# Attention in loop turns of 24 groups, one accumulator hand-over per four tiles, put masks from ScalarE; node pass two blocks ahead

## The diff under test

In attention the loop body has 24 groups instead of 6. The put masks no longer come from TensorE products: ScalarE makes them out of a row of node numbers `iota_n` and a column of negated edge positions (a new table `neg_cols`, one more small load per group), as Abs(iota + bias) for each tile and then one Relu(1 - d) for four tiles. The products of four tiles go to one pair of PSUM banks (`out_ps`) and are added by one `add_bank`, where there were two halves with a buffer each. VectorE loads window starts four at a time. The calls of each engine's body are put in a new order. In `nodes_one` the sum of the replicas and the products with W1 and W2 are made for block s+2 inside the body of block s, with doubled buffers (four for x) and two instead of four banks for q, k, v; loads wait for the first sums rather than for the layer norm.

```diff
+PERIOD = (("q", 1, 2), ("q", 1, 3), ("pick", 2, 0), ("pick", 2, 1), ("attr", 2, 0), ("q", 2, 0), ("pick", 2, 2),
+          ("q", 2, 1), ("attr", 2, 1), ("pick", 2, 3))
+UNROLL = 24
...
-                def out_pair(c, k, h):
+                def out_bank(c, k):
                     b = c.turn(2)
-                    if h == 0:
-                        pe.wait_ge(msg_ready, c.g * B + k + 1)
-                        pe.wait_ge(drained, fills.no("put", c, k) + 1)
-                    wait(pe, summed, c.g * A + k * S + 2 * h - 2)
-                    for i in range(2):
-                        s = 2 * h + i
+                    pe.wait_ge(msg_ready, c.g * B + k + 1)
+                    pe.wait_ge(put_ready, c.g * B + k + 1)
+                    wait(pe, summed, c.g * A + k * S)
+                    for s in range(S):
                         lanes = slice(s * Q + k * H, s * Q + (k + 1) * H)
-                        nc.tensor.matmul(out_ps[h][s * Q:s * Q + H, i, 1, :], weight[:, b, lanes], put[:, k % 2, s, :],
+                        nc.tensor.matmul(out_ps[s * Q:s * Q + H, 1, s, :], weight[:, b, lanes], put[:, k % 2, s, :],
                                          start=True, stop=True)
-                    for i in range(2):
-                        s = 2 * h + i
-                        mm = nc.tensor.matmul(out_ps[h][:, i, 0, :], msg[:, k % 2, s, :], put[:, k % 2, s, :],
+                    for s in range(S):
+                        mm = nc.tensor.matmul(out_ps[:, 0, s, :], msg[:, k % 2, s, :], put[:, k % 2, s, :],
                                               start=True, stop=True)
                     mm.then_inc(out_done, 1)
...
                     if mid:
                         q_fill(n, 2)
                     if old:
-                        put_fill(c, 1)
-                        out_pair(c, 0, 0)
-                    if mid:
+                        out_bank(c, 0)
+                    if mid:
+                        keys(n, 1)
                         q_fill(n, 3)
-                    if old:
-                        out_pair(c, 0, 1)
-                    if mid:
-                        keys(n, 1)
                     if new:
                         pick_fill(m, 0)
                     if old:
-                        out_pair(c, 1, 0)
-                    if new:
-                        attr_fill(m, 0)
-                    if mid:
-                        logits(n, 2)
-                    if old:
-                        out_pair(c, 1, 1)
+                        out_bank(c, 1)
                     if new:
                         pick_fill(m, 1)
-                    if mid:
+                        attr_fill(m, 0)
+                    if mid:
+                        logits(n, 2)
                         logits(n, 3)
-                    if old:
-                        put_fill(c, 2)
                     if new:
                         q_fill(m, 0)
                     if old:
-                        put_fill(c, 3)
-                        out_pair(c, 2, 0)
+                        out_bank(c, 2)
                     if new:
-                        q_fill(m, 1)
-                    if old:
-                        out_pair(c, 2, 1)
+                        pick_fill(m, 2)
                     if mid:
                         gather_ends(n)
                     if new:
                         keys(m, 0)
-                        pick_fill(m, 2)
+                        q_fill(m, 1)
                     if mid:
                         spread_carry(n)
                     if old:
-                        out_pair(c, 3, 0)
+                        out_bank(c, 3)
                     if new:
                         attr_fill(m, 1)
-                    if old:
-                        out_pair(c, 3, 1)
                     if mid:
                         spread_drop(n)
                     if new:
                         pick_fill(m, 3)
-                    if mid:
-                        turn_weight(n)
-                    if new:
                         logits(m, 0)
                         logits(m, 1)
                     if mid:
-                        put_fill(n, 0)
-                steps(pe, NG, 6, 6, (NG - 6) % 6 + 6, body)
+                        turn_weight(n)
...
-                def add_pair(c, start, k, h):
-                    dve.wait_ge(out_done, (c.g * B + k) * 2 + h + 1)
-                    for i in range(2):
-                        j = k * S + 2 * h + i
-                        wait(dve, summed, c.g * A + j)
-                        win = acc[:, :, bass.ds(start[j], P)]
-                        nc.vector.tensor_tensor(win, win, out_ps[h][:, i, :, :], ALU.add).then_inc(summed, 1)
+                def add_bank(c, k):
+                    i = c.turn(6)
+                    start = load_starts(dve, regs, start_row[0:1, i, k * S:(k + 1) * S], LAST)
+                    dve.wait_ge(out_done, c.g * B + k + 1)
+                    if k == 0:
+                        dve.wait_ge(decayed, c.g + 1)
+                    for s in range(S):
+                        wait(dve, summed, c.g * A + k * S + s)
+                        win = acc[:, :, bass.ds(start[s], P)]
+                        nc.vector.tensor_tensor(win, win, out_ps[:, :, s, :], ALU.add).then_inc(summed, 1)
+                def carry_decay(c):
+                    i = c.turn(6)
+                    wait_alone(dve, idx_in[i], c.uses(6) * 64, passed)
+                    first, = load_starts(dve, first_reg, first_row[0:1, i:i + 1], N - 1)
+                    dve.wait_ge(decay_ready, c.g + 1)
+                    wait(dve, summed, c.g * A)
+                    column = acc[:, :, bass.ds(first, 1)]
+                    nc.vector.tensor_tensor(column, column, decay[:].rearrange("p (a o) -> p a o", o=1), ALU.mult
+                                            ).then_inc(decayed, 1)
...
                 def body(c):
                     n, m = c.plus(1), c.plus(2)
                     old, mid, new = has(c), has(n), has(m)
-                    start = None
                     if old:
-                        i = c.turn(6)
-                        wait_alone(dve, idx_in[i], c.uses(6) * 48, passed)
-                        start = load_starts(dve, regs, start_row[0:1, i, :], LAST)
-                        first, = load_starts(dve, first_reg, first_row[0:1, i:i + 1], N - 1)
-                        dve.wait_ge(decay_ready, c.g + 1)
-                        wait(dve, summed, c.g * A)
-                        column = acc[:, :, bass.ds(first, 1)]
-                        nc.vector.tensor_tensor(column, column, decay[:].rearrange("p (a o) -> p a o", o=1), ALU.mult
-                                                ).then_inc(decayed, 1)
                         messages(c, 1)
-                        dve.wait_ge(decayed, c.g + 1)
-                        add_pair(c, start, 0, 0)
-                        add_pair(c, start, 0, 1)
+                        carry_decay(c)
+                        add_bank(c, 0)
                     if mid:
                         products(n, 2)
                     if old:
-                        add_pair(c, start, 1, 0)
+                        messages(c, 2)
                     if mid:
                         products(n, 3)
                     if old:
-                        add_pair(c, start, 1, 1)
-                        messages(c, 2)
+                        add_bank(c, 1)
                     if mid:
                         scan_forward(n)
-                    if old:
-                        add_pair(c, start, 2, 0)
-                    if mid:
                         scan_back(n)
-                    if old:
-                        add_pair(c, start, 2, 1)
-                    if mid:
                         place_ends(n)
                     if old:
                         messages(c, 3)
+                        add_bank(c, 2)
                     if mid:
                         carry_over(n)
                     if new:
...
                     if mid:
                         row_inflow(n)
                         row_peaks(n)
-                    if old:
-                        add_pair(c, start, 3, 0)
                     if new:
                         products(m, 1)
                     if old:
-                        add_pair(c, start, 3, 1)
+                        add_bank(c, 3)
                     if mid:
                         messages(n, 0)
...
-                def put_drain(n, k):
-                    nc.scalar.activation(put[:, k % 2], bank_full("put", n, k), ACT.Relu, scale=-1.0, bias=1.0
-                                         ).then_inc(drained, 1)
+                def put_masks(c, k):
+                    i = c.turn(6)
+                    act.wait_ge(idx_in[i], c.uses(6) * 64)
+                    wait(act, out_done, c.g * B + k - 1)
+                    for s in range(S):
+                        j = k * S + s
```

(125 more changed lines are left out.)

180 lines of the change are left out of this document (96 added, 84 removed).

## The program it belongs to

```python
relevant = segment_sum(x[src] * edge_weight[:, None], dst)
x = layernorm(x + relevant @ W1 + (relevant * x) @ W2)
q, k, v = (x @ Wq + bq, x @ Wk + bk, x @ Wv + bv)      # 8 heads of 16
e = edge_attr @ We + be                                # 64 -> 128
logits = ((q[dst] * k[src]).sum(-1) + (q[dst] * e).sum(-1)) / 4
m = segment_max(logits, dst)
ex = exp(logits - m[dst])
attn = ex / segment_sum(ex, dst)[dst]
out = segment_sum(attn[..., None] * v[src], dst) @ Wo + bo
x = layernorm(x + out)
```

## The kernel as it stood

| | us |
|---|---|
| time, median of 3 | 12215.67 |
| the profiled execution's own time | 12220.7 |
| its span | 12219.1 |
| PE busy, whole span | 7520.0 |
| DVE busy, whole span | 5346.8 |
| ACT busy, whole span | 2748.6 |
| POOL busy, whole span | 8212.5 |
| window 6600 to 6700 (node pass), 100 us: PE / DVE / ACT busy, granted clock | 59.57 / 39.13 / 9.84, 0.58 |
| window 7000 to 12000 (attention), 5000 us: PE / DVE / ACT / POOL busy, granted clock | 4400.71 / 2817.90 / 1679.38 / 2971.69, 0.93 |

### Profiler output for the unedited kernel

The page is one execution under the profiler, slowest core; times in us unless marked ns, Lnnn a source line. Parts: engine busy times, 40 slices in busy tenths (PEclk is TensorE's granted clock), DMA queues, the critical chain, the costliest instruction groups (busy, mean ns, idle before and its releaser), DMA issues. The chain is left out here.

```text
span 12219.1 us, 226192 instructions
## 1 busy us (share of the span) xinstructions
PE 7520.0 (62%) x52306; PEld 5760.8 (47%) x52306; DVE 5346.8 (44%) x20243; ACT 2748.6 (22%) x5257; POOL 8212.5 (67%) x6569
## 2 busy tenths in 40 slices
PE   1444444444444444444445788888888888888893
PEld 1433434343333434343333566666666666666662
DVE  3333333333333333333333555555555555555567
ACT  1111111111111111111110233333333333333330
POOL 2888888888888888888830666566666665666660
PEclk6666666666666666666665899999999999999995
DMA  8666666666666666666633555555555555555551
GB/s 200 106 105 107 106 106 106 106 106 106 107 105 107 106 106 106 106 106 106 107 97 115 152 157 157 155 157 156 157 157 156 157 158 156 157 156 157 156 155 44
DMA packets 2183253, 1565.16 MB, mean 128 GB/s; under 512 B 705332, under 2 KB 1965942, under 8 KB 2182260
## 3 DMA queue, kind: packets, MB, share of 16 engines
q0 software_dynamic: 628992, 668.10, 32.0%
q1 hardware_dynamic: 1553397, 886.72, 25.5%
HBM read 1269.40 MB, written 284.45 MB: 127 GB/s over the span
## 5 line engine op out<-in xcount | busy, mean ns | idle before, releaser
L502 POOL DMA_INDIRECT rel_sum<-sums,row x3224 | 5004.0, 1552 | 1205.5 <-issue 734.3
L995 POOL DMA_INDIRECT kv<-kv_rows,src_idx x3232 | 3129.7, 968 | 1996.3 <-DVE msg L1246 1043.7
L458 PE MATMUL coef_ps<-same,spread 128*128 128x128 f32 x6448 | 1626.8, 436 | 3590.2 <-DVE spread L431 2977.0
L458 PEld LDWEIGHTS coef_ps<-same,spread 128*128 128x128 f32 x6448 | 1419.1, 324 | 3765.2 <-DVE spread L431 3130.8
L1258 DVE TENSOR_TENSOR acc<-acc,out_ps 128x256 f32 x3232 | 1355.9, 420 | 1005.9 <-PE out_ps L1099 757.9
L445 DVE TENSOR_TENSOR row<-moved,src_col 128x8 int32<-128x8 f32 x403 | 69.4, 172 | 3778.2 <-DMA rel_sum<-sums,row 3778.2
L431 DVE TENSOR_SCALAR spread<-iota_n,rel_col,w_col 128x128 f32<-128x128 f32 x3224 | 1212.8, 381 | 0.0
L427 DVE SCALAR_TENSOR_TENSOR same<-src_bc,src_col,later 128x128 f32<-128x128 f32 x3224 | 1120.3, 347 | 179.5 <-DVE row L445 162.5
L1099 PE MATMUL out_ps<-put,msg 128*128 128x128 f32 x6464 | 1178.0, 306 | 0.0
L486 ACT ACTIVATE sums<-sum_ps 128x512 f32<-128x512 f32 x806 | 437.7, 594 | 2895.7 <-DMA rel_sum<-sums,row 2893.6
L1038 PE MATMUL ring_ps<-pick,q_win 128*128 128x128 f32 x6464 | 942.9, 291 | 191.0 <-issue 183.7
(11 more groups left out here) (179 smaller groups left out, 7090.1 us busy)
## 6 DMA issues: line engine op xcount, KB each, us to landing
q_win<-q_rows SPq DMA_DIRECT2D x3232, 64.0 KB
src_bc<-src_flat SPq DMA_DIRECT2D x403, 512.0 KB, 4.1
x_win<-in_x SPq DMA_DIRECT2D x3224, 64.0 KB
attr<-in_edge_attr SPq DMA_DIRECT2D x805, 128.0 KB
kv<-kv_rows,src_idx POOLq DMA_INDIRECT x3232
mark<-marks SPq DMA_DIRECT2D x808, 64.0 KB
rel_sum<-sums,row POOLq DMA_INDIRECT x3224, 3.3
rep<-rel_sum SPq DMA_DIRECT2D x100, 256.0 KB, 4.5
```

The costliest lines, as they stand in the source:

```text
L458: last = nc.tensor.matmul(coef_ps[k][:, i, :], spread[:, b, j, :], same[:, b, j, :], start=True, stop=True)
L502: pool.indirect_dma_start(out=rel_sum[r], out_offset=bass.IndirectOffsetOnAxis(ap=row[:, b, j:j + 1], axis=0), in_=sums[:, b, j, :], in_of ...
L995: pool.indirect_dma_start(out=kv[:, slot, j, :], out_offset=None, in_=kv_rows, in_offset=bass.IndirectOffsetOnAxis(ap=src_idx[:, i, u * U ...
```

## A guess before measuring

TensorE and its waits for VectorE were taken to bound the attention loop. 12216 less 580 (attention), less 125 (node pass), plus 5 (extra table) gave about 11515 us, range 11260 to 11780 us.

## Measured

The kernel now needs 8.8% less time.

| | before | after |
|---|---|---|
| time, median of 8 runs each | 12222.95 us | 11144.08 us |
| ratio, 95% interval | | 0.9118, 0.9108 to 0.9128 |
| node pass, up to VectorE's clearing of `acc` (start of that instruction) | 6765.0 us | 6575.5 us |
| attention, from there to the first division of the last stage | 5186 us | 4308 us |

What follows compares the result with a forecast made beforehand.

Steps and rivals of the forecast that it cites:

- TensorE bounded the old attention loop: Attention loop: bound by TensorE and its waits for VectorE, 25.5 us per group, about 23.0 us of it dense work.
- the four-tile hand-over: Attention, one output buffer instead of two halves: the next four tiles' products wait for four adds of 0.42 us.
- allowance of 0.9 us per group: Attention: new waits from the single output buffer, ScalarE's Abs work and VectorE near its limit, raising 21.4 to 22.3 us.
- a loop turn: Attention: TensorE waits 1.0 us per group where turns begin; turns fall from about 31 to 7, so most goes.
- 1.6 us per group for the put products: Attention: taking the put products off TensorE saves 306.0 us over 190 groups, 1.6 us each.
- Waits for VectorE: Attention: of TensorE's 1.6 us per group for the scan's ends, part goes, as VectorE loads window registers by fours.
- 16 us busy: Attention: VectorE's work per group, to which register loads are added, taken to be near its limit.
- 22.3 us per group: Attention: group time after the change, 21.4 us plus 0.9 us of new waits, against 25.5 us before.
- Node pass: Before attention: working two blocks ahead hides VectorE's y wait and part of the qkv wait, 5 us over 25 blocks, 125 us.
- The extra table: Preparation: one more small table, costing some 5 us.
- allowance of 60 us for head and tail: Attention: about 640 us saved over 202 groups, taken as 580 us because head and tail are not steady.

## Review

### Why the forecast of 11515 us was 371 us too high

**The main cause of the gain.** Attention lost 878 us, 4.4 us in each of 202 groups, and the node pass 189 us. Alone in the kernel before, issuing the four thin products of a bank together (`weight` times put mask, eight output partitions each) gave 313 us, and the longer loop turns gave 274 us; together with the new node pass they took 740 of the 1079 us. The other 335 us came with the ScalarE masks, the new order of calls and the register loads by fours, which no run separates. The largest part that a run tried alone, 313 us, is the one that the forecast did not have.

**Right: TensorE bounded the old attention loop.** The forecast took its work and its waits for VectorE as the bound. Issuing four thin products side by side took 1.2 us of TensorE's work out of each group (from start to start; 1.5 us by durations) and the kernel fell by 1.55 us per group.

**Wrong, the largest step: the four-tile hand-over was booked as a cost only.** The forecast saw that the next bank's products must wait for four adds, and put that into an allowance of 0.9 us per group. That wait is 0.1 us per group in the changed kernel, and 2.1 us in all in the kernel before with only this wait and order. What it overlooked is in the shape: each of the four `weight` products writes 8 partitions of its own, and four of them (eight records) take 0.41 us where a pair (four records) takes 0.39 us. The group's cost for them fell from 3.2 us (608.3 us of TensorE over 190 groups) to 1.7 us (326.2 over 195). The Trainium skill, page "TensorE: Matmul & The Clock Gate", section "Part 3: Packing small matmuls — row/col tiling", says that matmuls whose outputs start at different 32-partition positions run in the array at the same time, and gives a measured 2.38 times for three of them. The trace agrees for four: twice the records in 0.41 us instead of 0.39 us.

**Mis-sized: a loop turn.** It was priced at 1.0 us per group by the row of TensorE's issue waits, 5.9 us a turn. The kernel before with 24 groups per turn instead of 6 gave 274 us, 1.4 us per group, 11.4 us for each turn saved. Besides the 5.9 us of idle time, TensorE's granted clock is 0.50 to 0.53 for the 8.5 us from its first product after the turn on, and its products run slower (0.79 us for two records, then 1.44 us for six, where all eight took 1.06 to 1.16 us inside a turn). The step from group to group over the turn, 32.3 us against 23.3 us, would have told most of it.

**Wrong: 1.6 us per group for the put products.** They were counted as a full gain, and by the durations of their records, which overlap their neighbours; from their starts to the next product's the four sets of a group in the kernel before take 0.34, 0.31, 0.23 and 0.32 us, 1.2 us. With the masks made by ScalarE in the old order of calls, in the kernel before, the kernel was 215 us slower (12436 us): 1.8 us per group of waiting for masks came in for the products that went. In the changed kernel, with its new order of calls, putting the products back on TensorE costs only 27 us, as TensorE waits 1.5 us per group for query windows there (287.0 us over 195 groups).

**Waits for VectorE: more went than the words say, as much as the sum took.** In words most of the wait at turns and part of the wait for the scan's ends were to go; the sum, 23.0 less 1.6 giving 21.4 us, takes off all of both. The wait for the ends (300.6 us over 190 groups, 1.6 us each) did go entirely. It stayed with the ScalarE masks alone (1.6 us) and with thin products, turns and node pass together (1.4 us), so the new order or the register loads by fours are left as what removed it. VectorE's "16 us busy" should read 14.3 us (2723.22 over 190 groups); nothing in the sum hangs on it.

**Not seen: the next limits.** 22.3 us per group was built from TensorE and VectorE alone. The group came to 21.0 us, and there SyncE's queue holds it: its waiting fell from 4.8 to 0.1 us per group. Taking four of its transfers (3.3 us) out of each group gave 115 us, and GpSimd's gathers, 1.25 us from one to the next, stopped it at 20.3 us. (A part of the 115 us may be the DMA engines', whose share went from 0.70 to 0.68.) The Trainium skill, page "DMA: Bandwidth & Descriptors", section "Issuing engines are not separate DMA queues", says that issuing on several engines saves only the sequencer's time, which is "usually small relative to the DMA itself". How long these transfers run, no row here shows, so the ratio isn't tested; what counts is that issue times add up in one queue, 15.6 us of a group of 21.0 us, with 4.9 us of gaps in which registers are loaded. No run moved transfers to another engine. The forecast priced neither queue, and did not ask about GpSimd, 61% busy in the window before (2945.41 of 4850 us), where 0.30 us of each step of 1.25 us is not counted as busy.

**Node pass: right in kind, short in size.** Both waits were to shrink by 5 us per block; the block fell by 8.1 us, because besides the y wait (5.7 us) nearly 2 us of the q, k, v wait went (5.8 to 3.8 us), with TensorE's granted clock at 0.76 instead of 0.59. That is 189 us instead of 125 us. The extra table, forecast at 5 us, shows as 1.9 us: by so much later the node pass starts.

**The sum.** Attention gave 878 us where 580 us were forecast, 298 us more, and the node pass 64 us more: 362 of the 371 us. The allowance of 60 us for head and tail was near (4.5 us of the steady window times 202 is 909 us, 31 us above 878); the group itself was the miss, 21.0 us against 22.3 us. An estimate from the figures above: 25.5 us, less 1.5 (thin products), 1.4 (turns), 1.6 (ends) and 1.2 (put products), is 19.8 us of TensorE; with the 1.5 us wait for query windows it is 21.3 us, against 21.0 us measured. The forecast had the allowance at plus 0.9 where the hand-over gave minus 1.5.

### What to carry to other kernels

Look at the output partitions of small products: four that write 8 partitions each, 32 partitions apart, and stand next to one another in the program cost about as much as two of them (0.41 us against 0.39 us), so a larger buffer hand-over can pay for the wait that it brings. Price a loop turn by the step from group to group across it, not by one engine's wait. Before crediting work taken off the busiest engine, ask how close the queues stand behind it: an issuing engine whose waits shrink to nothing is the next bound, and an engine shown as 76% busy (GpSimd, 2965.12 of 3900 us) may have no slack if there is a gap between its instructions that isn't counted.

### What was not expected of the hardware

- Indirect gathers of 128 rows on GpSimd start every 1.25 us back to back, 0.95 us busy and 0.30 us that no semaphore explains; when they run without a pause the attention window still shows GpSimd at 76% busy.
- An Abs on ScalarE from SBUF with a column as bias takes 0.39 us for 128x128 f32 (1.26 us for four in a row), and a Relu of 128x512 SBUF to SBUF 0.63 us, where the copy of 128x128 from PSUM took 0.28 us and the same Relu out of PSUM 0.59 us.
- A loop turn costs TensorE its clock as well: 0.50 to 0.53 of full speed for the 8.5 us behind its first wait of 3.70 us, a second wait of 2.27 us included.
- Records of products overlap: four bf16 products with a record of 0.39 us put only 0.22 us between the starts of their neighbours, so a sum of durations overstates what taking them out gives back.
